# LSTM scan in four groups of two experts instead of two groups of four

**Profiler page.** The page is one execution under the profiler, slowest core; times in us unless marked ns, Lnnn a source line. Parts: engine busy times, 40 slices in busy tenths (PEclk is TensorE's granted clock), DMA queues, the critical chain, the costliest instruction groups (busy, mean ns, idle before and its releaser), DMA issues. The chain is left out here.

```text
span 4596.0 us, 233183 instructions; the slowest of 8 cores (4545.2 to 4596.0 us)
## 1 busy us (share of the span) xinstructions
PE 4070.9 (89%) x103768; PEld 3133.9 (68%) x103768; DVE 3260.8 (71%) x14696; ACT 1691.4 (37%) x5548; POOL 652.6 (14%) x3070
## 2 busy tenths in 40 slices
PE   3664999969999999999999999999999999989735
PEld 1233333339888888888888888888888888865413
DVE  3333788825288888888888888888888888873338
ACT  1332466647533333333333333333333333323215
POOL 0000000000011121112112111211211121110003
PEclk5677899978899999999999999999999999998755
DMA  2137434245300000000000000000000000011020
GB/s 53 36 99 157 72 68 66 46 160 174 113 12 12 12 16 14 12 12 15 15 12 12 15 15 12 12 12 18 11 12 12 18 12 12 11 42 36 10 71 15
DMA packets 146819, 175.67 MB, mean 38 GB/s; under 512 B 22026, under 2 KB 131730, under 8 KB 144786
## 3 DMA queue, kind: packets, MB, share of 16 engines
q1 hardware_dynamic: 144658, 152.37, 13.5%
q0 software_dynamic: 1152, 8.39, 0.5%
HBM read 103.05 MB, written 57.43 MB: 35 GB/s over the span
## 5 line engine op out<-in xcount | busy, mean ns | idle before, releaser
L2040 PE MATMUL lstm_z_ps<-lstm_w_mv,lstm_h_st 128*32 128x256 f16 x47936 | 1588.8, 274 | 71.5 <-DVE lstm_gates L2105 5.9
L2047 PE MATMUL lstm_z_ps<-lstm_w_mv,lstm_h_st 128*32 128x256 f16 x47936 | 1570.4, 273 | 3.7 <-DVE lstm_h_st L2102 3.7
L2040 PEld LDWEIGHTS lstm_z_ps<-lstm_w_mv,lstm_h_st 128*32 128x32 f16 x47936 | 1145.2, 96 | 426.8 <-DVE lstm_h_st L2144 383.7
L2047 PEld LDWEIGHTS lstm_z_ps<-lstm_w_mv,lstm_h_st 128*32 128x32 f16 x47936 | 1284.2, 97 | 30.3 <-DVE lstm_h_st L2102 4.0
L2116 DVE STREAM_TRANSPOSE lstm_zt<-lstm_z_ps 128x192 f32<-128x192 f32 (+1 forms) x2996 | 931.0, 311 | 192.8 <-PE lstm_z_ps L2047 175.1
L2091 ACT ACTIVATE lstm_gates<-lstm_z 128x24 f32<-128x24 f32 x1498 | 334.0, 223 | 1572.7 <-DVE lstm_z L2120 1572.7
L2120 DVE TENSOR_REDUCE lstm_z<-lstm_zt 128x24 f32<-128x72 f32 (+1 forms) x2996 | 621.5, 207 | 51.2
L2076 POOL TENSOR_TENSOR lstm_hist<-lstm_o_scaled,lstm_tc 128x8 f32<-128x8 f32 x1498 | 313.2, 209 | 2296.3 <-DVE lstm_h_st L2144 2289.0
L2144 DVE TENSOR_TENSOR lstm_h_st<-lstm_o_scaled,lstm_tc 128x8 f16<-128x8 f32 x1498 | 294.8, 197 | 192.2 <-ACT lstm_tc L2096 4.8
L1657 DVE TENSOR_REDUCE atte_negmax<-atte_ring 128x1 f32<-128x749 f32 (+1 forms) x384 | 355.5, 934 | 103.9 <-PE atte_ring L1566 85.2
L2094 ACT ACTIVATE lstm_o<-lstm_z 128x8 f32<-128x8 f32 x1498 | 313.2, 209 | 221.5 <-DVE lstm_z L2120 15.7
(11 more groups left out here) (228 smaller groups left out, 2401.0 us busy)
## 6 DMA issues: line engine op xcount, KB each, us to landing
lstm_xw<-scratch_xw SPq DMA_DIRECT2D x60, 384.0 KB, 3.7
scratch_xw<-xw_x SPq DMA_DIRECT2D x24, 748.0 KB, 3.2
atte_q<-scratch_atte_q SPq DMA_DIRECT2D x96, 93.6 KB
atte_k<-scratch_atte_k SPq DMA_DIRECT2D x96, 93.6 KB
xw_raw<-in_wh POOLq DMA_DIRECT2D x8, 1024.0 KB, 9.4
scratch_xw<-xw_x SPq DMA_DIRECT2D x8, 752.0 KB, 5.0
scratch_atte_v<-attep_v SPq DMA_DIRECT2D x20, 256.0 KB, 7.7
atte_v<-scratch_atte_v SPq DMA_DIRECT2D x16, 320.0 KB
```

The lines of the kernel that those rows point to most:

```text
L2040: nc.tensor.matmul(z_ps[d][32 * tile:32 * tile + 32, 0:GATE_COLS * 32], hi_alone(d, e, k), w_mv[:, d, e, k, tile, 1], start=(e == 0 and k ...
L2047: mm = nc.tensor.matmul(z_ps[d][32 * tile:32 * tile + 32, 0:GATE_COLS * 32], lo_then_hi(d, e, k), w_mv[:, d, e, k, tile, 0], start=False, ...
```

**Starting point.**

| | before |
|---|---|
| time, median of 2 runs | 4663.92 us (4660.36 to 4667.48) |
| the profiled execution's own time | 4597.82 us |
| its span, slowest core (7) | 4596.0 us, granted clock 0.918 |
| PE (matmuls) busy, share of the span | 4070.9 us, 89% |
| VectorE busy | 3260.8 us, 71% |
| ScalarE busy | 1691.4 us, 37% |
| GpSimd busy | 652.6 us, 14% |
| in 100 us of the scan (2500 to 2600): PE, VectorE, ScalarE, GpSimd busy | 97.69, 83.32, 33.59, 19.54 us at granted clock 1.00 |

**Reference program.**

```python
def _lstm_dir(x, Wi, Wh, b):
    ...
    def step(carry, xt):
        h, c = carry
        zg = xt @ Wi + h @ Wh + b
        i, f, g, o = jnp.split(zg, 4, axis=-1)
        c = jax.nn.sigmoid(f) * c + jax.nn.sigmoid(i) * jnp.tanh(g)
        h = jax.nn.sigmoid(o) * jnp.tanh(c)
        return ((h, c), h)
...
hf = _lstm_dir(h, wif, whf, bf)
hb = _lstm_dir(h[:, ::-1], wibk, whbk, bbk)[:, ::-1]
```

**Patch.** The eight recurrences are split into four groups of two experts (g = 0, 1 forward, 2, 3 backward), each with its own PSUM bank and its own semaphores. Matmuls per step stay the same in number and shape, half as many to a group. Transpose, sum and tanh are done once for all four gates of a group. VectorE's order is software-pipelined over the groups: in one round it transposes and sums group n, makes the products, the cell and the output factor of group n - 1, and the high part of group n - 2. The low part moves from VectorE to GpSimd, which makes history, low part and the copy of the input part for each group; its history no longer waits for the high part. The final scaling of the history is cut into 16 pieces of one row instead of 4 pieces of four rows, for each 107 steps. The removed lines of ScalarE and VectorE, shown with the kernel before, are left out of the diff below.

```diff
-        h_st = sb("h_st", [P, D, E * (2 * WIN + 1) + SLOT], F16)
-        zt = sb("zt", [P, D, 2, GATE_COLS, (PARTS_IN + 1) * SLOT])
-        z_sb = sb("z", [P, D, GATE_COLS * E])
-        gates = sb("gates", [P, D, GATE_COLS * E])
-        o_sb = sb("o", [P, D, 2 * E])
-        o_scaled = sb("o_scaled", [P, D, 2 * E])
-        prod = sb("prod", [P, D, 4 * E])
-        tc_sb = sb("tc", [P, D, 2 * E])
-        z_ps = [ctx.enter_context(nc.psum_tensor(f"lstm_z_ps{d}", [P, BANK], F32)) for d in range(D)]
+        h_st = sb("h_st", [P, GROUPS, PAIR * (2 * WIN + 1) + SLOT], F16)
+        zt = sb("zt", [P, GROUPS, 2, GATE_COLS, (PARTS_IN + 1) * SLOT])
+        z_sb = sb("z", [P, GROUPS, GATE_COLS * PAIR])
+        gates = sb("gates", [P, GROUPS, (GATE_COLS + 4) * PAIR])
+        o_scaled = sb("o_scaled", [P, GROUPS, 2 * PAIR])
+        prod = sb("prod", [P, GROUPS, 4 * PAIR])
+        tc_sb = sb("tc", [P, GROUPS, 2 * PAIR])
+        z_ps = [ctx.enter_context(nc.psum_tensor(f"lstm_z_ps{g}", [P, BANK], F32)) for g in range(GROUPS)]
...
+        def members(g):
+            d, half = divmod(g, 2)
+            return d, slice(half * PAIR, (half + 1) * PAIR)
+
...
             pe.wait_ge(zeroed, 2)
             for j in range(T):
-                for d in range(D):
+                for g in range(GROUPS):
+                    d, own = members(g)
                     if j:
-                        pe.wait_ge(hi_done[d], j)
-                    for e in range(E):
+                        pe.wait_ge(hi_done[g], j)
+                    for s in range(PAIR):
                         for k in range(2):
                             for tile in range(4):
-                                nc.tensor.matmul(z_ps[d][32 * tile:32 * tile + 32, 0:GATE_COLS * 32], hi_alone(d, e, k),
-                                                 w_mv[:, d, e, k, tile, 1], start=(e == 0 and k == 0), stop=False)
+                                nc.tensor.matmul(z_ps[g][32 * tile:32 * tile + 32, 0:GATE_COLS * 32], hi_alone(g, s, k),
+                                                 w_mv[:, d, own.start + s, k, tile, 1], start=(s == 0 and k == 0), stop=False)
                     if j:
-                        pe.wait_ge(lo_done[d], j)
-                    for e in range(E):
+                        pe.wait_ge(lo_done[g], j)
+                    for s in range(PAIR):
                         for k in range(2):
                             for tile in range(4):
-                                mm = nc.tensor.matmul(z_ps[d][32 * tile:32 * tile + 32, 0:GATE_COLS * 32], lo_then_hi(d, e, k),
-                                                      w_mv[:, d, e, k, tile, 0], start=False, stop=(e == E - 1 and k == 1))
-                    mm.then_inc(z_ready[d], 1)
+                                mm = nc.tensor.matmul(z_ps[g][32 * tile:32 * tile + 32, 0:GATE_COLS * 32], lo_then_hi(g, s, k),
+                                                      w_mv[:, d, own.start + s, k, tile, 0], start=False,
+                                                      stop=(s == PAIR - 1 and k == 1))
+                    mm.then_inc(z_ready[g], 1)
...
-            def put(d, j):
+            def put(g, j):
+                d, own = members(g)
                 i = next(n for n, (_, b) in enumerate(CHUNK_OF) if j < b)
                 a, b = CHUNK_OF[i]
                 if j == a:
                     pool.wait_ge(xw_loaded[d][i % 2], 16 * (i // 2 + 1))
                 slot = j - a if d == 0 else b - 1 - j
-                nc.gpsimd.tensor_copy(zt[:, d, j % 2, :, PARTS_IN * SLOT:PARTS_IN * SLOT + E],
-                                      xw_sb[:, i % 2, d, :, slot].rearrange("p e m -> p m e")).then_inc(xw_put[d], 1)
-
-            def keep(i, d, half):
-                pool.wait_ge(lo_done[d], KEEP * (i + 1))
+                nc.gpsimd.tensor_copy(zt[:, g, j % 2, :, PARTS_IN * SLOT:PARTS_IN * SLOT + PAIR],
+                                      xw_sb[:, i % 2, d, own, slot].rearrange("p e m -> p m e")).then_inc(xw_put[g], 1)
+
+            def history(g, j):
+                o, tc = factors(g)
+                pool.wait_ge(h_factors[g], 2 * j + 2)
+                nc.gpsimd.tensor_tensor(now(g, j), o, tc, ALU.mult).then_inc(now_done[g], 1)
+
+            def low(g, j):
+                pool.wait_ge(now_done[g], j + 1)
+                pool.wait_ge(hi_done[g], j + 1)
+                nc.gpsimd.tensor_tensor(columns(g, 0), now(g, j), columns(g, 1), ALU.subtract).then_inc(lo_done[g], 1)
+
+            def keep(i, d, row):
                 first = i * KEEP if d == 0 else T - (i + 1) * KEEP
-                there = hist[:, d, half * E:(half + 1) * E, first:first + KEEP]
-                nc.gpsimd.tensor_tensor(there, there, w_inv[:, d * E:(d + 1) * E].rearrange("p (e o) -> p e o", o=1).to_broadcast([P, E, KEEP]),
-                                        ALU.mult).then_inc(kept, 1)
+                there = hist[:, d, row, first:first + KEEP]
+                e = row % E
+                nc.gpsimd.tensor_scalar(there, there, w_inv[:, d * E + e:d * E + e + 1], None, ALU.mult).then_inc(kept, 1)
 
             for j in range(2):
-                for d in range(D):
-                    put(d, j)
-            for j in range(T):
-                for d in range(D):
-                    o, tc = factors(d)
-                    pool.wait_ge(hi_done[d], j + 1)
-                    nc.gpsimd.tensor_tensor(now(d, j), o, tc, ALU.mult).then_inc(now_done[d], 1)
-                    if j + 2 < T:
-                        put(d, j + 2)
-                    if j >= KEEP and 3 <= j % KEEP < 5:
-                        keep(j // KEEP - 1, d, j % KEEP - 3)
-            for d in range(D):
-                for half in range(2):
-                    keep(T // KEEP - 1, d, half)
-            pool.wait_ge(kept, 4 * (T // KEEP))
+                for g in range(GROUPS):
+                    put(g, j)
+            for n in range(GROUPS * T + 2):
+                j2, g2 = divmod(n - 2, GROUPS)
+                j1, g1 = divmod(n - 1, GROUPS)
+                if n >= 2:
+                    history(g2, j2)
+                if n >= 2:
+                    low(g2, j2)
+                if n >= 1 and j1 + 2 < T:
+                    pool.wait_ge(z_done[g1], j1 + 1)
+                    put(g1, j1 + 2)
+                if n >= 2 and j2 >= KEEP and g2 == 3:
+                    i, row = divmod(j2 - 2, KEEP)
+                    if i >= 1 and row < 4 * E:
+                        if row == 0:
+                            for g in range(GROUPS):
+                                pool.wait_ge(lo_done[g], KEEP * i)
+                        keep(i - 1, *divmod(row, 2 * E))
+            for g in range(GROUPS):
+                pool.wait_ge(lo_done[g], T)
+            for row in range(4 * E):
+                keep(T // KEEP - 1, *divmod(row, 2 * E))
+            pool.wait_ge(kept, 4 * E * (T // KEEP))
 
         @block.scalar
         def _(act):
...
+            for n in range(GROUPS * T + 1):
+                j, g = divmod(n, GROUPS)
+                if n < GROUPS * T:
+                    act.wait_ge(z_done[g], j + 1)
+                    nc.scalar.activation(gates[:, g, 0:GATE_COLS * PAIR], z_sb[:, g], ACT.Tanh, scale=0.5).then_inc(tanh_done[g], 1)
+                if n:
+                    j, g = divmod(n - 1, GROUPS)
+                    act.wait_ge(c_done[g], j + 1)
+                    nc.scalar.activation(tc_sb[:, g], gates[:, g, 8 * PAIR:10 * PAIR], ACT.Tanh, scale=0.5).then_inc(h_factors[g], 1)
 
         @block.vector
         def _(dve):
...
             nc.vector.memset(h_st[:], 0.0).then_inc(zeroed, 1)
             nc.vector.memset(gates[:], 0.0).then_inc(zeroed, 1)
             dve.wait_ge(zeroed, 2)
...
+
+            def turn(g, j):
+                dve.wait_ge(z_ready[g], j + 1)
+                nc.vector.transpose(zt[:, g, j % 2, :, 0:PARTS_IN * SLOT], z_ps[g][:, 0:GATE_COLS * 32]).then_inc(turned[g], 1)
+
+            def total(g, j):
+                if j == 0:
+                    dve.wait_ge(xw_put[g], 1)
+                dve.wait_ge(turned[g], j + 1)
+                terms = zt[:, g, j % 2].rearrange("p m (x n) -> p m n x", n=SLOT)[:, :, 0:PAIR]
+                nc.vector.tensor_reduce(z_sb[:, g].rearrange("p (m e) -> p m e", e=PAIR), terms, AX, ALU.add).then_inc(z_done[g], 1)
+
+            def products(g, j):
+                dve.wait_ge(tanh_done[g], j + 1)
+                two = lambda x: x.rearrange("p (a b) -> p a b", a=2)
+                i_f = two(gates[:, g, 0:4 * PAIR])
+                g_c = two(gates[:, g, 4 * PAIR:12 * PAIR])[:, :, 0:2 * PAIR]
+                nc.vector.scalar_tensor_tensor(two(prod[:, g]), i_f, 1.0, g_c, ALU.add, ALU.mult).then_inc(prod_done[g], 1)
+
+            def cell(g, j):
+                dve.wait_ge(prod_done[g], j + 1)
+                nc.vector.scalar_tensor_tensor(gates[:, g, 8 * PAIR:10 * PAIR], prod[:, g, 2 * PAIR:4 * PAIR], 0.5,
```

(73 more changed lines are left out.)

**Outcome.** The edit saved 1.3% of the run time.

The changed kernel takes 0.987 of the time before, with a 95% interval of [0.981, 0.993]. The lowest times are 4497.02 us after and 4556.69 us before, 60 us or 1.3% apart; over all its runs the changed kernel has a median of 4579.86 us, the kernel before 4653.77 us. In many executions of either kernel the cores of one die are granted a lower TensorE clock and take some per cent longer, and the two runs that gave 4663.92 us as the time before were of that kind, so the ratio, which leaves such executions out, is what the change is judged by.

A forecast was written before the change was run, and what follows sets the result against it. The scan's loop of TensorE and VectorE was taken as the bound: VectorE 0.91 and recurrence 0.90 us a group, 0.92 with loss. That made 3.68 us a step against 3.83, saving 112 us over 749 steps: 4555 us, range 4440 to 4720.

The forecast's parts named there:

- The lone wait of TensorE is spread, the floor is 3.30 us: Scan step: four groups spread TensorE's 0.16 + 0.37 us wait for the high part; 3.83 us less 0.53 leaves 3.30.
- VectorE needs 0.91 us a group: VectorE in the scan: transpose 0.38, sum 0.13, four short instructions of 0.10 us each; 3.64 us a step.
- The recurrence allows 0.90 us a group: Scan's dependency chain: matmuls to transpose 1.17, transpose 0.38, high part 0.20, hand-over 0.05; 1.80 us in two group periods.
- some loss where these close limits meet: Allowance in the scan on top of VectorE's 0.91 us a group, giving 0.92 us, or 3.68 us a step.
- Slower, because short instructions wait on semaphores that come just late: VectorE's short instructions fail to pack: 1.00 us a group, 4.00 us a step, 127 us more, 4790 us; slower chance 0.19.
- three operations a group: GpSimd in the scan: about three operations the size of a 0.21 us tanh per group, fitting under 0.91 us.

**Why the prediction was right in direction and too large in its gain.**

**The cause of the measured 1.3%.** The change does what it was hoped to do to the loop: where nothing stops it, a step of the scan shrank from 3.83 to 3.49 us, which over 749 steps is 255 us. But TensorE's code comes in blocks of 256 instructions, which is exactly one step, and a block's packet starts only after the block before it has been entered; in the steps that stop, the medians of the trace are 1.16 us until it starts, 1.16 us for the packet and 1.41 us until its code is used, 3.73 us. A step of 3.83 us hid this, one of 3.49 us does not: 433 of 749 steps on core 0 (411 on core 7) stop in mid-stream, and the mean step from 2000 to 3000 us is 3.756 us. (3.832 - 3.756) x 749 = 57 us is left; the scan as a whole shrank by 42 us between the slowest cores and 68 us between the medians of the cores, and 60 us was measured. On core 7 these stops are 155 of the 179 us by which the steps exceed 3.49 us. The evidence: with the high part's matmuls made half as many and twice as long, 192 instructions a step for the same columns (the second half of h left out of that product), the changed kernel took 4323.51 us at its lowest (about 0.95 of the kernel before), its median step was 3.473 us and no wait for "issue" was left, while the same edit in the kernel before changed nothing (ratio 0.9995, interval 0.9955 to 1.0036). And with 32 more instructions a step the stops moved to places 256 instructions apart.

**"The lone wait of TensorE is spread, the floor is 3.30 us": the first half right.** The waits of 0.16 and 0.37 us for the high part are gone from the loads. The floor was too low: taking the idle time of the loads off the step left 3.30 us, but with code in time and matmuls busy for 999.74 of 1000 us (the run with 192 instructions a step) the median step is 3.473 us, since loads run ahead of matmuls and their idle time is not all the engine's.

**"VectorE needs 0.91 us a group": mis-sized.** The transpose was right: 0.38 us forecast for 256 columns, 0.38 measured. The four short instructions were put at 0.10 us each and the sum at 0.13; three of them start 0.04, 0.07 and 0.07 us ahead of their followers, and the sum 0.14 us; the fourth, the output factor, has only a transpose behind it that waits for TensorE. Up to the start of the output factor a round has used 0.70 us of 0.87. The price had been read from one instruction alone, the low part's subtraction of 8 elements (0.11 us), which VectorE no longer makes.

**"The recurrence allows 0.90 us a group": close.** From the first load of a group to its transpose, 1.17 us was forecast; 2500.39 to 2501.57 is 1.18 us. The high part's instruction with half the elements lasts 0.13 us, not 0.20, and its hand-over 0.06: (0.38 + 0.13 + 0.06 + 1.18) / 2 = 0.87 us, and 0.87 is what was measured. TensorE's own work and the recurrence end at the same figure.

**The term that was left out, and the step that failed.** The prediction priced TensorE by the time of its matmuls and by waits for data, and never by its code. The allowance of 0.01 us a group for "some loss where these close limits meet" would have had to be 0.07 us: 3.756 / 4 = 0.94 us a group against the 0.87 that the data allow. The two misses are of opposite sign (0.04 us a group too much for VectorE, 0.06 too little for what disturbs the loop), so it is luck that the forecast of 3.68 us a step landed only 0.08 us from the 3.756 measured; its saving of 112 us is still twice the one that came. The outcome it gave the highest chance, faster by over 2% (0.50), did not come; the measured 1.3% lies within 2%, to which it gave 0.31. The time forecast, 4555 us, counted from 4663.92 us; from the lowest time before, 4556.69 us, the same saving gives 4445 us, where 4497.02 us was measured.

**"Slower, because short instructions wait on semaphores that come just late": did not happen.** No wait of VectorE's short instructions shows in a round. ScalarE kept up: VectorE waited 0.4 us in the whole scan for its tanh of the cell. GpSimd, whose busy time went from 652.6 to 1742.8 us, nearly did: the loads waited for its low part in 105 of 749 steps, 27 us in all on core 0 and 30 us on core 7, and in 88 of the 105 on core 0 a piece of history scaling, some 0.57 us long, ran in the same step, ahead of the low part in GpSimd's queue. The prediction gave GpSimd three operations a group and had no term for these pieces.

**What to carry to other kernels.**

Count the instructions of a step as well as its work. TensorE's code has a pace of its own: this kernel used up 256 instructions in 3.49 us and was stopped, while the kernel before, with 256 in 3.83 us, ran nearly free; before speeding up a long unrolled stream of short matmuls, compare the packets of the instruction queue with the time of the work between them. A stop of the same engine in the same place, "issue" in the middle of a run that no semaphore divides, is the sign, and fewer, longer matmuls are the cure to try. Work that is put on a helper engine between two links of a recurrence (here the pieces of history scaling) is felt once the loop is tight.

**What was not expected of the hardware.**

- The packet with the next block starts late: 1.16 us (median) after TensorE resumes behind the boundary; it lasts 1.16 us in steps that stop and 1.03 us over all, and its instructions run 1.41 us after it ended. That last figure was nearly the same wherever TensorE had stopped for its code: 1.41 and 1.45 us on cores 0 and 7 of the changed kernel, 1.41 and 1.40 us on core 2 of the changed kernel and of the kernel before with more waits, whatever the start.
- The stops crowd at 0.27 and 0.54 us, and so the lengths of the steps at 3.49, 3.74 and 4.02 us. What makes the unit of 0.27 us is not known.
- A satisfied wait in TensorE's stream isn't free: 32 more instructions of this kind a step, with their part in the fetching of code, added 1.15 us to a step of the kernel before (4.98 against 3.83 us), although that kernel's TensorE waited 0.53 us in each step.
- When a packet of code is due while data packets fill the DMA engines (63.5% of them), it starts 2.33 us after the boundary instead of 1.16, and that step takes 4.84 instead of 3.49 us.
